# Window attention in two layers on eight cores: input normalisation ahead of the low part on GpSimd, first exponential ahead of the second key copy on ScalarE, weights prepared one layer at a time

## What was changed

Pool's queue has the normalisation of `later` ahead of the low part of `after`. ScalarE's queue has the first exponential ahead of the second key copy. The first two strips are normalised by VectorE. The constants of the two layers have semaphores of their own, those of the second layer are prepared in the last step of the fill, and the mask is loaded ahead of the second layer's weights.

```diff
--- before.py
+++ after.py
@@ -51,7 +51,6 @@
 
 EARLY_STATS = {-2: range(STRIPS, STRIPS + 3), -1: range(STRIPS + 3, STAT_LEAD)}
 BIAS_STEPS = 14
-CONSTS = 10
 WARM = (9, 3, 8)
 STEPS = 2 * TOTAL
 ALONE = LAG
@@ -231,13 +230,14 @@
 
 
         group_loaded = sem("group_loaded")
-        consts_in = sem("consts_in")
+        consts_in = {s: sem(f"consts_in_{s}") for s in "AB"}
+        mask_in = sem("mask_in")
         bias_in = sem("bias_in")
         buffers_set = sem("buffers_set")
         banks_set = sem("banks_set")
         consts_set = sem("consts_set")
-        w_split = sem("w_split")
-        weights_ready = sem("weights_ready")
+        w_split = {s: sem(f"w_split_{s}") for s in "AB"}
+        weights_ready = {s: sem(f"weights_ready_{s}") for s in "AB"}
 
         x_loaded = [sem(f"x_loaded{i}") for i in range(STRIPS)]
         y_stored = [sem(f"y_stored{i}") for i in range(2)]
@@ -326,12 +326,30 @@
 
             return probs[st.n % 2][:, 2 * half:2 * half + 2]
 
+        def normalise(engine, queue, st):
+
+
+            s, strip = st.stream, st.strip
+            at_least(queue, v_done, st.n - 2)
+            img = strip // STRIPS
+            queue.wait_ge(stats_cur[s], img * 2 + 2)
+            if s == "B":
+                queue.wait_ge(x1_padded, img * 3 + 3)
+            off = ring_at(strip)
+            start = SHIFT * PITCH + SHIFT if s == "A" else 0
+            v = rows(xr if s == "A" else x1r, off + start, 0)
+            src = bass.AP(v.tensor, v.offset, [v.ap[0], [WS, WINS], [PITCH, WS], [1, WS]])
+            dst = xn[st.n % 3][:, :].rearrange("p (w q) -> p w q", q=WPAD)[:, :, 0:N]\
+                .rearrange("p w (i j) -> p w i j", j=WS)
+            engine.tensor_scalar(dst, src, cur_mean[s][:, :], cur_rstd[s][:, :],
+                                    ALU.subtract, ALU.mult).then_inc(norm_done, 1)
+
         def load_weights(queue, s):
 
-            queue.dma_start(w_qkv[s][:, :], qkv_w[s]).then_inc(consts_in, 16)
-            queue.dma_start(w_proj[s][:, :], proj_w[s]).then_inc(consts_in, 16)
-            queue.dma_start(b_qkv[s][:, :], qkv_b[s].rearrange("(t p) -> p t", p=CH)).then_inc(consts_in, 16)
-            queue.dma_start(b_proj[s][:, :], proj_b[s].rearrange("(p o) -> p o", o=1)).then_inc(consts_in, 16)
+            queue.dma_start(w_qkv[s][:, :], qkv_w[s]).then_inc(consts_in[s], 16)
+            queue.dma_start(w_proj[s][:, :], proj_w[s]).then_inc(consts_in[s], 16)
+            queue.dma_start(b_qkv[s][:, :], qkv_b[s].rearrange("(t p) -> p t", p=CH)).then_inc(consts_in[s], 16)
+            queue.dma_start(b_proj[s][:, :], proj_b[s].rearrange("(p o) -> p o", o=1)).then_inc(consts_in[s], 16)
 
         block = ctx.enter_context(nc.Block())
 
@@ -353,8 +371,8 @@
 
             for strip in range(STRIPS):
                 load(strip)
+            sp.dma_start(mask_tab[:, :, :], mask).then_inc(mask_in, 16)
             load_weights(sp, "B")
-            sp.dma_start(mask_tab[:, :, :], mask).then_inc(consts_in, 16)
             for strip in range(STRIPS, LEAD):
                 load(strip)
 
@@ -436,24 +454,6 @@
                 for to, of in ((cur_mean[s], gmean[s]), (cur_rstd[s], grstd[s])):
                     nc.gpsimd.tensor_tensor(to[:, :], of[:, :], zero[:, :], ALU.add).then_inc(stats_cur[s], 1)
 
-            def normalise(st):
-
-
-                s, strip = st.stream, st.strip
-                at_least(pool, v_done, st.n - 2)
-                img = strip // STRIPS
-                pool.wait_ge(stats_cur[s], img * 2 + 2)
-                if s == "B":
-                    pool.wait_ge(x1_padded, img * 3 + 3)
-                off = ring_at(strip)
-                start = SHIFT * PITCH + SHIFT if s == "A" else 0
-                v = rows(xr if s == "A" else x1r, off + start, 0)
-                src = bass.AP(v.tensor, v.offset, [v.ap[0], [WS, WINS], [PITCH, WS], [1, WS]])
-                dst = xn[st.n % 3][:, :].rearrange("p (w q) -> p w q", q=WPAD)[:, :, 0:N]\
-                    .rearrange("p w (i j) -> p w i j", j=WS)
-                nc.gpsimd.tensor_scalar(dst, src, cur_mean[s][:, :], cur_rstd[s][:, :],
-                                        ALU.subtract, ALU.mult).then_inc(norm_done, 1)
-
             def low_part(st):
 
 
@@ -479,16 +479,16 @@
 
             spread_of("A", 0)
             publish("A", 0)
-            normalise(step_at(0))
+            pool.wait_ge(norm_done, 2)
 
             def step(u, before, prev, cur, nxt, after, later):
                 if later is not None and later.strip % STRIPS == 0:
                     publish(later.stream, later.strip // STRIPS)
                 at_phase(cur, (SPREAD, PAD), statistics)
+                if later is not None and later.n > 1:
+                    normalise(nc.gpsimd, pool, later)
                 if after is not None:
                     low_part(after)
-                if later is not None:
-                    normalise(later)
                 if cur is not None:
                     normalise_probs(cur, 0)
                     normalise_probs(cur, 1)
@@ -503,7 +503,7 @@
             nc.scalar.activation(warm[:, :], eps[:, :], ACT.Exp)
             act.wait_ge(x_loaded[3], 16)
             load_weights(act, "A")
-            act.dma_start(ident[:, :], ident_in).then_inc(consts_in, 16)
+            act.dma_start(ident[:, :], ident_in).then_inc(consts_in["A"], 16)
 
             def exponentials(st, half):
 
@@ -555,13 +555,14 @@
 
             mean_copy(act, "A", 0)
             var_copy(act, "A", 0)
-            act.wait_ge(consts_in, 16 * CONSTS)
-            act.wait_ge(weights_ready, 1)
+            act.wait_ge(weights_ready["A"], 1)
             act.wait_ge(buffers_set, 1)
             act.wait_ge(banks_set, 2)
 
             def step(u, before, prev, cur, nxt, after, later):
                 if nxt is not None:
+                    if nxt.stream == "B" and nxt.strip == 0:
+                        act.wait_ge(weights_ready["B"], 1)
                     copy_keys(nxt, 0)
                     copy_queries(nxt)
                 if prev is not None:
@@ -570,10 +571,11 @@
                     high_part(after)
                 if prev is not None:
                     copy_probs(prev, 1)
+                if cur is not None:
+                    exponentials(cur, 0)
                 if nxt is not None:
                     copy_keys(nxt, 1)
                 if cur is not None:
-                    exponentials(cur, 0)
                     exponentials(cur, 1)
                 at_phase(cur, (MEAN, VAR), stat_copy(act), order="BA")
                 if prev is not None:
@@ -618,24 +620,27 @@
             channel_stats("A", 0)
 
 
-            dve.wait_ge(consts_in, 16 * CONSTS)
-            for s in "AB":
-                nc.vector.tensor_copy(w_hi[s][:, :], w_qkv[s][:, 0:2 * CH]).then_inc(w_split, 1)
-            dve.wait_ge(w_split, 2)
-            for s in "AB":
+            def prepare_weights(s):
+
+                dve.wait_ge(consts_in[s], 16 * (5 if s == "A" else 4))
+                nc.vector.tensor_copy(w_hi[s][:, :], w_qkv[s][:, 0:2 * CH]).then_inc(w_split[s], 1)
+                nc.vector.tensor_scalar(b_k_pair[s][:, :], one_head[:, :], b_qkv[s][:, 1:2], None, ALU.mult)
+                nc.vector.tensor_scalar(b_q_scaled[s][:, :], b_qkv[s][:, 0:1], SCALE[s], None, ALU.mult)
+                dve.wait_ge(w_split[s], 1)
                 nc.vector.tensor_tensor(w_lo[s][:, :], w_qkv[s][:, 0:2 * CH], w_hi[s][:, :].bitcast(F32),
-                                        ALU.subtract)
-            for s in "AB":
-                nc.vector.tensor_scalar(b_k_pair[s][:, :], one_head[:, :], b_qkv[s][:, 1:2], None, ALU.mult)
-            nc.vector.tensor_scalar(b_q_scaled["A"][:, :], b_qkv["A"][:, 0:1], SCALE["A"], None, ALU.mult)
-            nc.vector.tensor_scalar(b_q_scaled["B"][:, :], b_qkv["B"][:, 0:1], SCALE["B"], None, ALU.mult)\
-                .then_inc(weights_ready, 1)
+                                        ALU.subtract).then_inc(weights_ready[s], 1)
+
+            prepare_weights("A")
             dve.wait_ge(buffers_set, 1)
+            for n in range(2):
+                normalise(nc.vector, dve, step_at(n))
 
             def add_table(st):
 
 
                 at_least(dve, scores_done, st.n + 1)
+                if st.n == 0:
+                    dve.wait_ge(mask_in, 16)
                 if st.stream == "A":
                     last = int(st.strip % STRIPS == STRIPS - 1)
                     first = 0 if last else PAIRS - 1
@@ -713,6 +718,8 @@
                 if cur is None and after is not None:
                     for c in EARLY_STATS[u]:
                         chunk_stats(c)
+                    if nxt is not None:
+                        prepare_weights("B")
                 if cur is not None and cur.stream == "A" and cur.strip + STAT_LEAD < TOTAL:
                     chunk_stats(cur.strip + STAT_LEAD)
                 if cur is not None:
@@ -746,8 +753,7 @@
             warm_up(WARM[1])
```

(5 more changed lines are left out.)

## The computation

```python
def _L0_conv_ref(x, qkv_w, qkv_b, proj_w, proj_b):       # DIM 128, 4 heads, WS 7, SHIFT 3
    shifted = jnp.roll(x, shift=(-SHIFT, -SHIFT), axis=(1, 2))
    qkv = _window_partition(shifted) @ qkv_w + qkv_b
    ...
    attn = jnp.einsum('wnhd,wmhd->whnm', q, k) * SCALE
    attn = softmax(attn + attn_mask)
    out = jnp.einsum('whnm,wmhd->wnhd', attn, v).reshape(-1, N, DIM) @ proj_w + proj_b
    return jnp.roll(_window_reverse(out), shift=(SHIFT, SHIFT), axis=(1, 2))
# layer 1 is the same without shift and mask, with attn + rel_bias
x = x + _L0_conv_ref(_gn(x), ...)     # x: (64, 56, 56, 128)
x = x + _L1_conv_ref(_gn(x), ...)
```

## Baseline

| | before |
|---|---|
| time, median of 3 | 745.87 us (744.43 to 746.75) |
| profiled execution: time, span of the slowest core | 744.83 us, 741.6 us |
| TensorE matmul / weight load busy | 717.0 us (97%) / 617.3 us (83%) |
| VectorE, ScalarE, GpSimd busy | 652.6 (88%), 647.3 (87%), 578.0 us (78%) |
| granted TensorE clock, mean of a core | 0.988 to 0.994 |
| Pool `xn` normalisation, mean of one | 1713 ns (from `xr`), 1714 ns (from `x1r`), 64 each |
| Pool `xn_lo`, mean of one | 946 ns, 128 times |
| Pool `probs` multiplication, mean of one | 855 ns, 256 times |
| ScalarE `probs` exponential, mean of one | 556 ns, 256 times |

### Its profile

How to read it: one execution, slowest core, us unless ns; L and a number is a source line. 1 busy time by engine, 2 the same in 40 slices (tenths; PEclk the granted TensorE clock), 3 DMA queues, 4 the chain that set the end, 5 groups by cost and what they waited for, 6 DMA issues and landing times.

```text
span 741.6 us, 36343 instructions; the slowest of 8 cores (738.6 to 741.8 us)
## 1 busy us (share of the span) xinstructions
PE 717.0 (97%) x15440; PEld 617.3 (83%) x15440; DVE 652.6 (88%) x1350; ACT 647.3 (87%) x1442; POOL 578.0 (78%) x644
## 2 busy tenths in 40 slices
PE   5699999999999999999999999999999999999996
PEld 5588888888888888888888888888888888888884
DVE  4589999999989899998998989998988888998885
ACT  1599999999989999999999999999999999999994
POOL 3588797787877888888878878778788788788771
PEclk9899999999999999999999999999999999999998
DMA  8400221011111011111111101000000000010111
GB/s 220 116 16 3 51 56 26 25 48 48 30 48 47 27 47 41 50 35 48 36 42 48 48 25 52 25 15 25 25 13 25 26 21 18 25 36 35 36 46 45
DMA packets 22312, 30.56 MB, mean 41 GB/s; under 512 B 4823, under 2 KB 21000, under 8 KB 22152
## 3 DMA queue, kind: packets, MB, share of 16 engines
q1 hardware_dynamic: 21032, 27.85, 12.8%
q10 hardware_dynamic: 1120, 0.40, 0.2%
HBM read 15.36 MB, written 12.85 MB: 38 GB/s over the span
## 4 chain that ended last, share of the span: by engine, by line
POOL 65%; issue 16%; PE 12%; DVE 2%; DMA 2%; ACT 1%; SPq 1%; POOLq 1%; ACTq 0%
POOL xn L454 25%; POOL probs L471 23%; POOL xn_lo L461 14%; PE low_banks L781 2%; PE low_banks L795 2%; DMA xr<-in_x 2%; PE q_bank L823 2%; PE low_banks L769 2%; PE o_banks L811 2%; PE k_bank L758 1%; POOL x1r L408 1%; DVE sums L696 1%; POOL grstd_A L431 0%; POOL grstd_B L431 0%; SPq L351 0%
## 5 line engine op out<-in xcount | busy, mean ns | idle before, releaser
L461 POOL TENSOR_TENSOR xn_lo<-xn,xn_hi 128x392 fp32r<-128x392 f32 x128 | 121.0, 946 | 132.8 <-ACT xn_hi L545 132.7
L471 POOL TENSOR_TENSOR probs<-probs,inv_sums 128x392 f32<-128x392 f32 x256 | 213.0, 855 | 8.6 <-DVE inv_sums L704 8.2
L696 DVE TENSOR_REDUCE sums<-probs 128x8 f32<-128x392 f32 x256 | 136.8, 534 | 36.8 <-ACT probs L513 32.5
L781 PE MATMUL low_banks<-ident,probs 113*113 113x113 f32 x1024 | 147.3, 272 | 6.4 <-POOL probs L471 3.1
L781 PEld LDWEIGHTS low_banks<-ident,probs 113*113 113x113 f32 x1024 | 127.4, 177 | 25.7 <-POOL probs L471 17.0
L665 DVE TENSOR_TENSOR logits<-low_banks,neg_max 128x392 f32<-128x392 f32 x256 | 131.1, 554 | 1.0
L521 ACT COPY probs_t<-low_banks 128x392 f32<-128x392 f32 x256 | 126.5, 495 | 3.5 <-PE low_banks L781 3.5
L657 DVE TENSOR_REDUCE neg_max<-low_banks 128x16 f32<-128x784 f32 x128 | 124.7, 974 | 4.5
L513 ACT ACTIVATE probs<-logits 128x392 f32<-128x392 f32 x256 | 125.2, 556 | 0.9 <-DVE logits L665 0.6
L769 PE MATMUL low_banks<-k_pair,q_t 64*49 64x98 f32 x4096 | 120.6, 251 | 1.1 <-ACT k_pair L526 0.9
L526 ACT ACTIVATE k_pair<-k_bank,b_k_pair_A,one_head 128x392 f32<-128x392 f32 x128 | 89.3, 698 | 24.8 <-PE k_bank L761 24.6
(11 more groups left out here) (94 smaller groups left out, 1207.1 us busy)
## 6 DMA issues: line engine op xcount, KB each, us to landing
out<-y_t SPq DMA_DIRECT2D x64, 196.0 KB, 2.1
xr<-in_x SPq DMA_DIRECT2D x56, 206.5 KB, 3.5
xr<-in_x SPq DMA_DIRECT2D x8, 295.0 KB
bias_tab<-in_bias_rev SPq DMA_DIRECT2D x49, 0.8 KB
mask_tab<-in_mask SPq DMA_DIRECT2D x1, 392.0 KB, 6.2
w_qkv_B<-in_qkv_w_B SPq DMA_DIRECT2D x1, 192.0 KB, 6.3
w_qkv_A<-in_qkv_w_A ACTq DMA_DIRECT2D x1, 192.0 KB, 6.7
group_avg<-in_group ACTq DMA_DIRECT2D x1, 64.0 KB, 3.1
```

What stands on the lines that cost most here:

```text
L461: nc.gpsimd.tensor_tensor(xn_lo[:, :].rearrange("p (w q) -> p w q", q=N), windows_of(xn[st.n % 3]), xn_hi[:, :].bitcast(F32).rearrange("p ...
L471: nc.gpsimd.tensor_tensor(heads, heads, inv, ALU.mult).then_inc(probs_done, 1)
L696: nc.vector.tensor_reduce(sums[:, 2 * half:2 * half + 2, :].rearrange("p h j -> p (h j)"), heads_of(st, half).rearrange("p h j k -> p (h j ...
L781: last = nc.tensor.transpose(pt_banks[0:PAIR_ROWS, half, b * 128:b * 128 + PAIR_ROWS], probs[st.n % 2][0:PAIR_ROWS, 2 * half + h, 2 * pp:2 ...
```

## Forecast, written ahead of the run

GpSimd (Pool) was taken to pace the almost always busy TensorE with a 5.4 us loop. Saving 0.15 us in every second of about 112 steps, 8.4 us, less about 1 us for channel statistics, gave 738.5 us, range 733 to 743.5.

## On the chip

Change in run time: +0.42%.

The changed kernel took 747.95 us (median of 12 runs), the kernel before, run beside it, 744.43 us (12 runs): a ratio of 1.0042, 95% interval 1.0033 to 1.0051. It is slower by about 3.5 us, where 738.5 us was forecast.

What follows compares the result with a forecast made beforehand.

Steps and rivals of the forecast that it cites:

- Pool paces the steps, and its normalisation fits into its wait for the high part: GpSimd (Pool) has a 5.4 us loop; its 1.71 us normalisation moves into the wait of about 1.05 us.
- Ordinary steps go from 5.54 and 5.39 us in turn to 5.39: Distances between score group starts on TensorE: 5.39 us is taken as the step where Pool's lateness does not count.
- The sum of 8.4 us: Gain in undisturbed steps: 0.15 us in every second of about 112 steps.
- The earlier exponential helps: ScalarE's earlier first exponential brings the first reciprocal some 0.5 us forward, helping Pool's probabilities come about 0.6 us earlier.
- The second key copy can move back by one exponential: ScalarE's copy moves back about 0.5 us, ending near 406.0 us; the scores that need it begin at 406.39.
- Steps with channel statistics give back about 1 us: About 1 us lost where VectorE's logits are late and the exponential would hold the second key copy.
- The strongest way to the slower side: Exponential waits for logits in most steps, copy overruns 0.4 us room, scores start perhaps 0.08 us later per step: 756 us.
- The start gives little: First layer's weights still wait for the identity; second layer's preparation leaves, two VectorE normalisations enter: no change, within 0.5 us.

## Review

### Why the prediction was wrong

The main cause: the first exponential, put ahead of the second key copy on ScalarE, makes that copy end later, and in 18 of the 128 steps TensorE's small matmuls for the group means and variances wait for it, with all of TensorE's queue behind them. Counted from the start of the score matmuls before it, the copy of those steps ended at 5.10 us instead of 4.63, 0.47 us later (mean of the eight cores). Those steps grew from 5.74 to 6.20 us, 8.25 us together; six steps behind the channel statistics lost another 2.45 us. Pool's new order gave back 5.85 us in the ordinary steps. With ScalarE's order alone put back, the changed kernel took 736.68 us instead of 747.95; with only the group matmuls moved behind the attention matmuls of the same step, 739.68 us. The early exponential alone, in the kernel before, took 755.57 us against 744.67.

- Pool paces the steps, and its normalisation fits into its wait for the high part: right. Pool's new order alone, in the kernel before, took 737.78 us against 744.67. TensorE's waits for the probabilities fell from 11.8 us (52 waits, between 100 and 700 us) to 1.4 us.
- Ordinary steps go from 5.54 and 5.39 us in turn to 5.39: right about where they go, as all but two of them measured 5.40 us on average. The sum of 8.4 us was too high. Counted were 112 such steps, half of them long; there are 100 outside the fill and the steps with statistics, 42 of them were long (5.53 us on average), and they gave 5.9 us in the changed kernel (546.61 to 540.76) and 6.5 us with Pool's order alone. The difference of 0.6 us lies in two steps in which VectorE adds the whole mask and the logits are late: they took 5.68 us each in the changed kernel and 5.40 us with the exponential put back.
- The earlier exponential helps, as the first reciprocal comes 0.5 us earlier: it came about 0.4 us earlier (5.31 us behind the start of the scores instead of 5.69, in ordinary steps), but that was worth nothing. With the exponential back in its old place and Pool's new order kept, ordinary steps still took 5.40 us.
- The second key copy can move back by one exponential, since the scores that need it begin 0.4 us after its new end: this is the step that failed. It holds in ordinary steps, where the scores still began 0.34 us after the copy. But the scores are not the only instructions that wait for the copy. The group matmuls write two columns of the bank (a section of TensorE's result memory, PSUM) that the key copies read, and the kernel makes them wait for both copies. In the kernel before such a matmul began at 240.84 us, 0.06 us after the copy's end at 240.78, and in the other 17 steps too it began 0.05 to 0.07 us after it: its room was nil. The copy came 0.47 us later and the step grew by 0.46 us. The prediction read the room from an ordinary step, where this wait is absent.
- The Trainium skill gives a reason for that wait on the page "PSUM — Partial Sum Buffer", section "PSUM bank collisions raise a hardware error": a bank is to be guarded as a whole between two engines, per quadrant of partitions, not by address, so disjoint columns do not free the matmul from waiting. No run here left the wait out, so no run here shows it. The Trainium skill says on the same page, section "Engine vs sequencer instructions", that TensorE's matmuls start and complete in program order. The trace agrees: the attention, which does not need the key copy, began right behind the held matmuls, at 244.03 us behind 243.72.
- Steps with channel statistics give back about 1 us: the mechanism was right, the size was not. In the step looked at the logits are late, the exponential waits 0.62 us and holds the key copy, and the scores wait 0.44 us. The six such steps lost 2.45 us together.
- The strongest way to the slower side is an exponential that waits for its logits in most steps: it waited 7 times between 100 and 700 us, 3.6 us in all. The kernel became slower in another way, through a few steps of a kind that had not been priced.
- The start gives little: right within what can be seen. The weights still waited for the identity (19.85 us, where it was 19.98 us, mean of the eight cores), and the first scores began at 26.28 us instead of 26.78, mean of the cores, with 24.4 to 28.1 us between the cores. Two kernels that differ only in this part (both with Pool's new order and ScalarE's old one; the part is the preparation, the loads and the first two normalisations) took 736.68 us with the new preparation and 737.78 us without; how much of these 1.1 us is this part stays open.

### What to carry to other kernels

Before an instruction is moved back in an engine's queue, list everything that waits for it (its readers, and what overwrites its source), rare steps included, and read the room of each reader in a step where it occurs: a reader that begins 0.05 to 0.07 us after the instruction's end, wherever it occurs, has none, however much room the ordinary step shows. A loss of 0.46 us in 18 of 128 steps outweighed a gain of 0.06 us in 100. Where a change has two parts, price each by itself: here one was worth 6.9 us, and the other cost 10.9 us for an earlier result that set the length of no step.

### What the runs showed of the hardware

The same normalisation (128x392 values, a subtraction and a multiplication by one scalar per partition each) took 0.48 us on VectorE, twice in the start of the changed kernel, and 1.71 us on Pool, 3.5 times as long. Pool's subtraction of two tensors of the same size took only 0.95 us, though the normalisation reads one tensor. The normalisation also reads and writes its values window by window; no run tells what the operation costs on Pool apart from this order of reading.
